# SAGE products: residual added by TensorE through the identity, sums copied out by ScalarE, final selection on Pool

**Profile.** One profiled execution on the slowest core, in us unless ns is written; L12 is line 12 of the kernel. 1 busy time (PEld: TensorE's weight loads), 2 busy tenths in 40 slices (PEclk: granted clock), 3 DMA queues, 4 the chain that ended last, 5 costly groups with the idle time before them and its releaser, 6 DMA issues. The chain is left out here.

```text
span 5992.5 us, 93885 instructions
## 1 busy us (share of the span) xinstructions
PE 4505.5 (75%) x23436; PEld 3409.7 (57%) x23437; DVE 3875.6 (65%) x7190; ACT 2042.4 (34%) x4777; POOL 2938.7 (49%) x2826
## 2 busy tenths in 40 slices
PE   0789999999589999999859859664655555356996
PEld 0656666666476666666649859653433343334554
DVE  6678888888667888888766657695444444732332
ACT  0145555555415555555533324330000000223332
POOL 0067777776017777777400012306777777053332
PEclk6899999999899999999979979896677777558998
DMA  6466666665246666666430030013333333133333
GB/s 93 161 195 198 192 190 190 191 190 172 62 159 202 197 192 189 190 192 191 128 96 0 0 112 1 8 37 96 102 104 104 104 104 104 43 125 85 54 54 83
DMA packets 357916, 732.54 MB, mean 122 GB/s; under 512 B 73235, under 2 KB 205225, under 8 KB 357377
## 3 DMA queue, kind: packets, MB, share of 16 engines
q0 software_dynamic: 194912, 575.52, 34.0%
q1 hardware_dynamic: 156372, 143.87, 8.7%
q10 hardware_dynamic: 6350, 9.60, 0.5%
HBM read 627.96 MB, written 107.19 MB: 123 GB/s over the span
## 5 line engine op out<-in xcount | busy, mean ns | idle before, releaser
L1009 POOL DMA_INDIRECT rows_a<-kv_scratch,att_idx x848 | 863.0, 1018 | 888.0 <-ACT att_idx L1046 643.0
L752 POOL DMA_INDIRECT rows_a<-k_scratch,sage_sum_idx x832 | 797.8, 959 | 452.5 <-issue 450.1
L1009 POOL DMA_INDIRECT rows_c<-kv_scratch,att_idx x816 | 877.1, 1075 | 268.5 <-issue 241.9
L1467 PE MATMUL ps<-rows_a 128*128 128x258 f32 x1664 | 612.0, 532 | 466.9 <-DMA rows_a<-k_scratch,sage_sum_idx 325.2
L1147 PE MATMUL ps<-attention_rows_b,att_work 128*128 x3328 | 851.4, 396 | 49.1 <-DVE att_work L1255 30.4
L1066 ACT ACTIVATE attention_rows_b<-ps x1664 | 649.3, 390 | 588.0 <-PE ps L1161 409.0
L1467 PEld LDWEIGHTS ps<-rows_a 128*128 128x128 f32 x1664 | 419.0, 264 | 659.6 <-DVE sage_rows_b L1445 410.4
L1445 DVE TENSOR_TENSOR sage_rows_b<-sage_rows_b,ps 128x258 f32 x832 | 353.0, 424 | 557.5 <-PE ps L1467 355.2
L1147 PEld LDWEIGHTS ps<-attention_rows_b,att_work 128*128 128x128 f32 x3328 | 598.4, 192 | 164.5 <-issue 88.9
L1161 PE MATMUL ps<-rows_a,att_work 128*128 128x264 f32 x1696 | 515.8, 430 | 63.1 <-issue 51.9
L1161 PE MATMUL ps<-rows_c,att_work 128*128 128x264 f32 x1632 | 504.6, 429 | 36.5 <-issue 30.1
(11 more groups left out here) (418 smaller groups left out, 9492.5 us busy)
## 6 DMA issues: line engine op xcount, KB each, us to landing
kv_scratch<-rows_c SPq DMA_DIRECT2D x100, 256.0 KB
slot_in<-rows_c SPq DMA_DIRECT2D x1, 13674.0 KB
rows_a<-slot_in SPq DMA_DIRECT2D x106, 129.0 KB, 2.0
rows_a<-kv_scratch,att_idx POOLq DMA_INDIRECT x848
rows_a<-k_scratch,sage_sum_idx POOLq DMA_INDIRECT x832, 2.7
rows_c<-kv_scratch,att_idx POOLq DMA_INDIRECT x816
h_scratch<-rows_a SPq DMA_DIRECT2D x2, 6400.0 KB
rows_a<-h_scratch SPq DMA_DIRECT2D x50, 256.0 KB
```

The source lines that it names most:

```text
L752: pool.indirect_dma_start(ring[:, slot, 0:D], None, table, bass.IndirectOffsetOnAxis(ap=idx[:, slot:slot + 1], axis=0)).then_inc(landed[sl ...
L1009: pool.indirect_dma_start(r.halves[h][:, u, 0:KV], None, c.kv_dram[:, :], bass.IndirectOffsetOnAxis(ap=idx[:, slot:slot + 1], axis=0)).the ...
L1467: mm = pe.matmul(c.ps[:, to:to + nw], s_buf[:, q, u, :], rhs, start=True, stop=True)
```

**Starting point.**

| What | Value |
|---|---|
| Time, median of 3 runs | 5998.88 us (5998.45 to 6000.68) |
| Span of the profiled execution | 5992.5 us |
| TensorE (PE) busy, whole span | 4505.5 us (75%) |
| VectorE (DVE) busy, whole span | 3875.6 us (65%) |
| ScalarE (ACT) busy, whole span | 2042.4 us (34%) |
| Pool busy, whole span | 2938.7 us (49%) |
| Stretch 3870 to 4056 us, which holds the loop of the SAGE products: DVE / PE / ACT / Pool busy | 178.40 / 113.20 / 55.93 / 0.00 us of 186.00 us |
| Granted TensorE clock in that stretch, as a share of full speed | 0.90 |

**Reference program.**

```python
def _maxk(x, k):                                   # k = 32
    _, idx = jax.lax.top_k(x, k)
    rows = jnp.arange(x.shape[0])[:, None]
    mask = jnp.zeros_like(x).at[rows, idx].set(1.0)
    return x * mask
h_self = feat @ W_self                             # feat = layernorm(x), 6250 x 256
h_neigh = feat @ W_neigh
h_sparse = _maxk(h_neigh, MAXK)
summed = jax.ops.segment_sum(h_sparse[src], dst, num_segments=n)
neigh = summed / jnp.maximum(deg, 1.0)[:, None]
return h_self + neigh                              # the caller: x = x + this
```

**Modification.** TensorE adds a third product to each W_self accumulation, with the identity as weights and the resident rows of x as the moving operand, so that PSUM holds x + h @ W_self. ScalarE copies this sum from PSUM to `rows_c` after its two copies of `neigh`. VectorE no longer does the addition nor the last operation of the selection; it signals `picked`, and Pool compares `left` with NEG and multiplies with `neigh`, two operations a tile in place of one.

```diff
--- before.py
+++ after.py
@@ -2058,7 +2058,20 @@
         stored, buf_free, gate = [sem(f"stored{u}") for u in range(4)], sem("buf_free"), sem("gate")
         f = Front(c, s, "sage", rows, rows_t, c.rows_c)
         scale_step, var_ready, rooted, scaled = (sem(n) for n in ("scale_step", "var", "root", "scaled"))
+        picked, pool_gate, marked = sem("picked"), sem("pool_gate"), sem("marked")
         with nc.Block() as block:
+            @block.gpsimd
+            def _(pool):
+                def body(g, parity, last):
+                    for u in range(2):
+                        b = 2 * parity + u
+                        pool.wait_ge(picked, g * 2 + u + 1)
+                        pool.sem_inc(pool_gate, 1)
+                        pool.tensor_scalar(left[:, b, :], left[:, b, :], NEG, None, ALU.is_equal).then_inc(marked, 1)
+                        pool.wait_ge(marked, g * 2 + u + 1)
+                        pool.tensor_tensor(left[:, b, :], left[:, b, :], neigh[:, b, :], ALU.mult).then_inc(ready, 1)
+                groups(pool, body)
+
             @block.sync
             def _(sp):
                 sp.dma_start(w[:, :, 0:D], w_self.rearrange("(k p) n -> p k n", p=P)).then_inc(loaded, 16)
@@ -2101,7 +2114,10 @@
                         a.wait_ge(buf_free, g * 2 + u + 1)
                         at = (4 + parity) * 512 + u * D
                         a.activation(neigh[:, b, :], c.ps[:, at:at + D], ACT.Copy).then_inc(neigh_out, 1)
+                    a.activation(c.rows_c[:, bass.ds(g * 2 * D, 2 * D)], c.ps[:, (2 + parity) * 512:(3 + parity) * 512],
+                                 ACT.Copy).then_inc(out_done, 1)
                 groups(a, body)
+                a.wait_ge(out_done, GROUPS2 + 2)
 
             @block.tensor
             def _(pe):
@@ -2126,7 +2142,10 @@
                             for k in range(2):
                                 x = rows_t[:, parity, k * 2 * P + u * P:k * 2 * P + u * P + P]
                                 mm = pe.matmul(c.ps[:, at:at + D], x, w[:, k, half * D:(half + 1) * D],
-                                               start=(k == 0), stop=(k == 1))
+                                               start=(k == 0), stop=(half == 1 and k == 1))
+                        at = (2 + parity) * 512 + u * D
+                        mm = pe.matmul(c.ps[:, at:at + D], c.ident[:, :], c.rows_c[:, bass.ds((g * 2 + u) * D, D)],
+                                       start=False, stop=True)
                     mm.then_inc(f.used, 1)
                 groups(pe, body)
 
@@ -2137,9 +2156,6 @@
                 row_scales(v, c, Chain(v, scale_step), var_ready, rooted, scaled)
 
                 def body(g, parity, last):
-                    v.wait_ge(f.used, g + 3)
-                    to = c.rows_c[:, bass.ds(g * 2 * D, 2 * D)]
-                    v.tensor_tensor(to, to, c.ps[:, (2 + parity) * 512:(3 + parity) * 512], ALU.add).then_inc(out_done, 1)
                     v.wait_ge(neigh_out, g * 2 + 6)
                     tiles = [(u, 2 * parity + u) for u in range(2)]
                     for r in range(4):
@@ -2156,10 +2172,7 @@
                                             NEG).then_inc(step, 1)
                         v.wait_ge(step, n + 3)
                     v.wait_ge(step, (g + 1) * 2 * STEPS)
-                    for u, b in tiles:
-
-                        v.scalar_tensor_tensor(left[:, b, :], left[:, b, :], NEG, neigh[:, b, :], ALU.is_equal,
-                                               ALU.mult).then_inc(ready, 1)
+                    v.sem_inc(picked, 2)
                 groups(v, body)
                 v.wait_ge(ready, NT)
 
```

**Effect.** The kernel needs nearly the same time, 0.22% more.

The changed kernel takes 6010.85 us (median of 10 runs, 6008.85 to 6015.47), the kernel before in the same comparison 5999.32 us (10 runs). The ratio is 1.0022, with a 95% interval from 1.0014 to 1.003: 0.22% slower, about 11.5 us. The profiled executions differ by 6007.0 - 5992.5 = 14.5 us.

What follows compares the result with a forecast made beforehand. The TensorE-ScalarE loop, at 7.5 us a group, was to set the pace: 8 us over 24 groups, with first products and end together still about +8, plus 4 for slow bursts; 6011 us, range 6002 to 6023.

Steps and rivals of the forecast that it cites:

- the other side of the forecast: In the stage, copy and identity products overlap the loop, VectorE keeps the pace at 5.8 us, kernel ends near 5967 us.
- the first products: TensorE's products at the start of the stage, ahead of the 24 groups: they add 0.9 us.

**Why the prediction was right.**

The kernel became 0.22% slower, 6010.85 us against 5999.32, and 6011 us had been forecast, with about even chances for slower by over 0.2% and for within 0.2%.

**Main cause.** The work that left VectorE was put on a loop between TensorE and ScalarE (products, copies out, staging of the next rows, transposes, next products), which had run hidden behind VectorE and had only 7.17 - 6.0 = 1.2 us a group of two tiles to spare. The two identity products put 0.86 us on it and the copy of the sums 0.48 us. At 7.27 us the loop became the pace itself, so that VectorE's savings could not count in it. And TensorE's slow bursts (the products of a group at the lower level of its clock), until then hidden, now cost 1.7 us each: six of them are 10.0 of the 13.6 us by which the stage grew, from 183.0 to 196.6 us. The slower pace at the full clock is 2.3 us, and the end of the stage 1.3. Shown by runs: with the selection put back on VectorE, and the identity products and the copy of the sums left in, the ratio to the kernel before stays 1.0021, so TensorE's and ScalarE's part alone does it. With the copy merely moved behind the staging it is 0.9991, without the identity products 0.9992.

- *That VectorE set the pace before, at 7.17 us a group, and that a loop of 6.0 us ran hidden behind it*: right. With useless products added in TensorE's gaps, which bring its granted clock from 0.93 to 1.00, the kernel before does not change (ratio 1.0002, stage 183.0 us in both).
- *That the loop becomes 6.0 + 0.9 + 0.6 = 7.5 us, and that this costs 8 us*: right in kind, 0.2 us a loop too long. The copy was priced by its duration of 0.60 us; what it puts on the loop is the 0.48 us from its start to the next one's. At the full clock the loop is 7.27 us, which over 23 groups is 2.3 us above the old pace, and not 8.
- *That slow bursts cost 4 us*: too small. Six of 23 intervals between the copies of `neigh` are 8.9 to 9.0 us; all 23 take 177.2 us, which is 10.0 us more than 23 x 7.27. With the same useless products in the changed kernel all loops take 7.27 us and the stage goes from 196.6 to 186.5 us.
- *That Pool and the stores have slack, and Pool costs about 2.4 us at the end*: the slack is right (ScalarE waits 0.3 us in all for a buffer). At the end Pool's four operations take 3.3 us, and the next stage starts 6.4 us after VectorE's last operation and not 3.4. The one-input comparison was thought quicker than the two-input product, and is not: 847 against 726 ns for 128x256.
- *That VectorE would need 5.8 us a group, 1.4 us less than before, and the kernel gain 34 us if the loop did not hold it* (the other side of the forecast): not met, and too large. In the changed kernel VectorE takes 6.27 us for the one group in which it waits for nobody else, so at most 0.9 us a group, some 22 us over 24 groups, could have been gained. With only the selection on Pool, and the residual still added by VectorE, its group falls to 6.99 us and not to 6.45, since it now stands idle behind the last operation of a group (0.33 us, 0.75 us where the program's loop turns round), where it had no idle time before; the kernel takes 6002.23 us against 6006.73. The 1.4 us was also taken off for each of the last two groups, so that the end of the stage was forecast about 0.4 us shorter (2.4 - 2.8); it is 1.3 us longer.

So the sum came out in part by luck. The forecast had 8 us for the pace, 0.9 for the first products, -0.4 for the end of the stage and 4 for the slow bursts, together about 12; the traces of the two kernels show 2.3, 1.0, 1.3 and 10.0, together 14.6, and the medians differ by 11.5. A pace put too high by 6 us and slow bursts put too low by 6 us cancelled.

The clock, by this case's rows: between its bursts TensorE stood idle 2.3 us of each 7.27 us loop in the changed kernel, and its clock fell to the lower of its two levels (1.2 against 2.4 GHz) in about one loop of four; with the idle time cut to 0.6 us by useless products it stayed at the upper. The Trainium skill, "TensorE: Matmul & The Clock Gate", Part 1, says that the default state is throttled and that activity releases the throttle. The two runs with useless products, in the changed kernel and in the one before, agree: more work, granted clock 1.00 instead of 0.95 and 0.93. The Trainium skill, "GPSIMD Engine Reference", section 4, puts elementwise work on VectorE, Pool being about twice as slow for two inputs. Here too: an operation with two inputs of 128x512 f32 took Pool 1356 ns, and VectorE, with one of the inputs in PSUM, 680 ns.

What stays open: which loops fall to the lower level. With the loop at 6.8 to 7.0 us and 1.9 us idle (copy moved) only one of 23 did; with 6.4 us and 2.3 us idle (no identity products) one in four. No run varied that by itself. Nor did a run show what the idle time behind VectorE's last operation comes from.

**What to carry to other kernels.**

Before work is taken from the engine that sets the pace, measure the loop of the others where it runs free (here early in the stage, 6.0 us): the gain ends there at the latest, and what is moved onto that loop shortens its slack at the same time. The place counts as much as the engine: the same copy on the same engine put 0.48 us on each loop between a copy out and the next staging, and next to nothing in a wait that was there anyway; with the slow bursts that no longer came, moving it gave 0.3%. And once TensorE was on the path, its idle gaps cost twice here, by themselves and by a lower clock in the bursts that followed.

**What was not expected.**

- Useless products made the changed kernel's stage 10.1 us shorter (196.6 to 186.5 us), since TensorE kept its full clock; in the kernel before they changed nothing (183.0 us).
- Two operations that seem to cost VectorE 0.72 us a group gave only 0.18 us when they were taken away (7.17 to 6.99): idle time came in their place.
- On Pool a comparison of 128x256 f32 with a constant took longer (847 ns) than a product of two tiles of that size (726 ns).
- A copy of 128x512 from PSUM lasts 0.60 us by its row and occupies ScalarE for 0.48 us, start to start, when another follows.
